# One kernel: attention, ternary feed-forward, context experts and a top-2 mixture; three of four batches change from all experts to the two chosen ones

### What is the reference?

```python
x = x + relative_attention(layernorm(x), ctx)        # 16 heads, 77 keys per batch
x = x + bitlinear_ffn(layernorm(x))                  # ternary weights, width 512
x = x + context_experts(layernorm(x), ctx, ctx)      # gelu, 77 wide
x = x + _L1_ffn_ref(layernorm(x), ...)               # below; E=8 experts, K=2, D=128, H=256

def _L1_ffn_ref(x, rw1, rb1, rw2, rb2, ew1, eb1, ew2, eb2):
    t = x.reshape(b * f, d)
    logits = jax.nn.silu(t @ rw1 + rb1) @ rw2 + rb2
    vals, idx = jax.lax.top_k(logits, K)
    rows = jnp.arange(t.shape[0])[:, None]
    masked = jnp.full_like(logits, -jnp.inf).at[rows, idx].set(vals)
    w = jax.nn.softmax(masked, axis=1)
    eh = jax.nn.silu(jnp.einsum('td,edh->teh', t, ew1) + eb1[None])
    eo = jnp.einsum('teh,ehd->ted', eh, ew2) + eb2[None]
    y = t + jnp.einsum('te,ted->td', w, eo)
    return y.reshape(b, f, d)
```

### What was edited?

For the first three batches the experts no longer run over all tokens. The first two batches form one set, the third another. The router's choices give every token two destination rows, grouped by expert, each expert's part padded to a whole tile of 128 rows: 24 tiles for the set of two batches, 16 for the set of one. TensorE counts ranks with a triangular matrix of ones, VectorE makes row numbers. GpSimd writes the token rows to an HBM scratch by indirect DMA, 24 in all. For each of the 40 tiles it gathers the weights of the tile's expert (both layers and the first bias, 128 rows of 514 words) into a ring of eight. SyncE reads four tiles at once, TensorE transposes them, and a `k` step does two tiles: four full-precision matmuls of 128 columns a tile, Silu with the gathered bias, and the result goes to a second scratch. GpSimd gathers two rows for each token (24 DMAs), and VectorE adds them with their weights. The fourth batch runs all experts as before. The scratch is filled with zeros early, the values of the attention are held for two batches at a time instead of four, and the order list is a new one. The order list, moves of buffers and the tables of constants are left out here; the code is shifted left.

```diff
+SETS = ((0, 1), (2,))
+NTS = [GT * 2 * len(s) + E for s in SETS]
+TB = [sum(NTS[:s]) for s in range(len(SETS))]
+QS = [n // GT for n in NTS]
+PB = [b // 2 for b in TB]
+QB = [sum(QS[:s]) for s in range(len(SETS))]
+SET_OF = {g: s for s, gs in enumerate(SETS) for g in gs}
+DENSE = GROUPS - 1
+ST = GT * max(len(s) for s in SETS)
+WR = 8
+WCOLS = 2 * HID + 2
+EHR = 4
...
+xs_dram = [nc.dram_tensor(f"xs_scratch{i}", [NTS[i] * P, D], F32, kind="Internal").ap() for i in range(len(SETS))]
+ys_dram = [nc.dram_tensor(f"ys_scratch{i}", [NTS[i] * P, D], F32, kind="Internal").ap() for i in range(len(SETS))]
...
+sp.wait_ge(zeros_made, 1)
+for s in range(len(SETS)):
+    for i in range(0, NTS[s], 2 * GT):
+        n = min(2 * GT, NTS[s] - i)
+        sp.dma_start(xs_dram[s][P * i:P * i + P * n, :].rearrange("(a p) m -> p a m", p=P),
+                     yg[:, :, :, :].rearrange("p k t m -> p (k t) m")[:, 0:n, :]).then_inc(zeros_out, 16)
...
+        sp.wait_ge(full7, use7["pv", GT * (b - VR) + GT - 1] + 1)
+    rows = scratch[b].rearrange("n j m -> (n j) m")
...
+def xl_step(sq):
+    s, q = sq
+    k = QB[s] + q
+    sp.wait_ge(sc_done[s], 16 * 2 * GT * len(SETS[s]))
+    if k >= 2:
+        sp.wait_ge(full6, quad_use[k - 2] + 1)
+    sp.dma_start(xs[:, k % 2, :, :], quad_rows(xs_dram[s], q)).then_inc(x_in[k % 2], 16)
+def ys_step(sq):
+    s, q = sq
+    k = QB[s] + q
+    sp.wait_ge(ky_act, 2 * (k + 1))
+    sp.dma_start(quad_rows(ys_dram[s], q), yo[:, k % 2, :, :]).then_inc(y_out[k % 2], 16)
+def st_step(g):
+    if g == DENSE:
+        sp.wait_ge(acc_done, E)
+    else:
+        sp.wait_ge(ca_done, g + 1)
+    sp.dma_start(out[:, tiles(g), :], x[:, tiles(g), :]).then_inc(stored, 16)
...
+def wg_step(si):
+    s, i = si
+    n = TB[s] + i
+    pool.wait_ge(tid_done, s + 1)
+    if n >= WR:
+        pool.wait_ge(k2_pe, (n - WR) // 2 + 1)
+    nc.gpsimd.indirect_dma_start(wring[:, n % WR, :], None, d["wexp"], bass.IndirectOffsetOnAxis(tid[:, s, i:i + 1], 0)).then_inc(w_in[n % WR], 16)
+def sc_step(s):
+    pool.wait_ge(pos_done, s + 1)
+    if s == 0:
+        pool.wait_ge(zeros_out, 16 * sum(-(-n // (2 * GT)) for n in NTS))
+    for g in SETS[s]:
+        for k in range(2):
+            for i in range(GT):
+                c = ST * k + hot_tiles(g).start + i
+                nc.gpsimd.indirect_dma_start(xs_dram[s], bass.IndirectOffsetOnAxis(posi[:, s, c:c + 1], 0),
+                                             group(xk, g)[:, i, :], None).then_inc(sc_done[s], 16)
+def cg_step(g):
+    s = SET_OF[g]
+    last = QB[s] + QS[s]
+    for r in range(2):
+        pool.wait_ge(y_out[r], 16 * quads_before(r, last))
+    if g:
+        pool.wait_ge(ca_done, g)
+    for k in range(2):
+        for i in range(GT):
+            c = ST * k + hot_tiles(g).start + i
+            nc.gpsimd.indirect_dma_start(yg[:, k, i, :], None, ys_dram[s], bass.IndirectOffsetOnAxis(posi[:, s, c:c + 1], 0)).then_inc(yg_in, 16)
...
-def m_step(chunk):
-    g, k = chunk
-    act.wait_ge(e1_done, g * ECH + k + 1)
-    if g:
-        act.wait_ge(e2_done, (g - 1) * E + k // 2 + 1)
-    elif k == 0:
-        for r in range(BR):
-            act.wait_ge(band_out[r], 16 * len(range(r, UNITS, BR)))
-    nc.scalar.activation(ehT[:, k, :], ps[:, e1_bank(g, k), :], ACT.Silu, bias=eb1[:, k:k + 1]).then_inc(eh_done, 1)
+def m_step(k):
+    act.wait_ge(e1_done, k + 1)
+    if k >= EHR:
+        act.wait_ge(e2_done, (k - EHR) // 2 + 1)
+    nc.scalar.activation(ehT[:, k % EHR, :], ps[:, e1_bank(k), :], ACT.Silu, bias=eb1[:, k:k + 1]).then_inc(eh_done, 1)
+def xt_step(sq):
+    s, q = sq
+    k = QB[s] + q
+    act.wait_ge(full6, use6["xt", sq] + 1)
+    if k:
+        act.wait_ge(k1_pe, 2 * k)
+    nc.scalar.copy(xr[:, :, :], bank4(6)).then_inc(out6, 1)
+def k_step(sp_):
+    s, p = sp_
+    k = PB[s] + p
+    if 2 * p < NTS[s]:
+        act.wait_ge(k1_pe, k + 1)
+        if k >= 2:
+            act.wait_ge(k2_pe, k - 1)
+        for n in (2 * k, 2 * k + 1):
+            for c in range(2):
+                last = nc.scalar.activation(hr2[:, k % 2, n % 2, c, :], h_bank(n, c), ACT.Silu, bias=wring[:, n % WR, 2 * HID + c:2 * HID + c + 1])
+        last.then_inc(ks_act, 1)
+    if p:
+        k -= 1
+        act.wait_ge(k2_pe, k + 1)
+        if k >= 4:
+            act.wait_ge(y_out[k // 2 % 2], 16 * (k // 4))
+        nc.scalar.copy(yo[:, k // 2 % 2, 2 * (k % 2):2 * (k % 2) + 2, :], view(ps[:, 3, 0:2 * P], P)).then_inc(ky_act, 1)
...
+    if g in SET_OF:
+        nc.vector.tensor_tensor(mb[:, hot, :], EQ[:, 0, hot, :], EQ[:, 1, hot, :], ALU.add).then_inc(hot_done, 1)
...
+    nt = GT * len(SETS[s])
+    n, tiles_of = nt * E, NTS[s]
+    k = use7["rk", s]
+    dve.wait_ge(full7, k + 1)
+    nc.vector.tensor_copy(rks[:, 0:n + E], ps[:, 7, 0:n + E]).then_inc(out7, 1)
+    dve.wait_ge(out7, k + 1)
+    wide8 = lambda a: a.unsqueeze(1).to_broadcast([P, E, E])
+    link(nc.vector.tensor_tensor(view(cmp3[:, 0:E * E], E), rks[:, n:n + E].unsqueeze(2).to_broadcast([P, E, E]), wide8(iota128), ALU.is_gt))
+    link(nc.vector.tensor_reduce(out=cnt, in_=view(cmp3[:, 0:E * E], E), axis=AX.X, op=ALU.add))
+    link(nc.vector.tensor_tensor(view(cmp3[:, 0:E * E], E), view(tri, E), wide8(cnt), ALU.mult))
+    link(nc.vector.tensor_reduce(out=endi, in_=view(cmp3[:, 0:E * E], E), axis=AX.X, op=ALU.add))
+    link(nc.vector.tensor_tensor(base8, endi, cnt, ALU.subtract))
+    link(nc.vector.scalar_tensor_tensor(rank[:, 0:nt, :], base8.unsqueeze(1).to_broadcast([P, nt, E]), float(P), view(rks[:, 0:n], E), ALU.mult, ALU.add))
+    for c in range(2):
+        last = nc.vector.tensor_tensor(picked[:, c, 0:nt, :], EQ[:, c, 0:nt, :], rank[:, 0:nt, :], ALU.mult)
+    link(last)
+    for c in range(2):
+        last = nc.vector.tensor_reduce(out=pos[:, ST * c:ST * c + nt], in_=picked[:, c, 0:nt, :], axis=AX.X, op=ALU.add)
+    link(last)
+    for c in range(2):
+        last = nc.vector.tensor_copy(posi[:, s, ST * c:ST * c + nt], pos[:, ST * c:ST * c + nt])
+    last.then_inc(pos_done, 1)
+    link(nc.vector.tensor_tensor(view(cmp3[:, 0:tiles_of * E], E), endi.unsqueeze(1).to_broadcast([P, tiles_of, E]),
+                                 iotaT[:, 0:tiles_of].unsqueeze(2).to_broadcast([P, tiles_of, E]), ALU.is_le))
+    link(nc.vector.tensor_reduce(out=te[:, 0:tiles_of], in_=view(cmp3[:, 0:tiles_of * E], E), axis=AX.X, op=ALU.add))
+    link(nc.vector.tensor_scalar(te[:, 0:tiles_of], te[:, 0:tiles_of], float(E - 1), float(P), ALU.min, ALU.mult))
+    nc.vector.tensor_scalar(tid[:, s, 0:tiles_of], te[:, 0:tiles_of], pcol, None, ALU.add).then_inc(tid_done, 1)
+def ca_step(g):
+    dve.wait_ge(yg_in, 16 * 2 * GT * (g + 1))
+    dve.wait_ge(out7, use7["rb", g] + 1)
+    for k in range(2):
+        for i in range(GT):
+            t = GT * g + i
+            last = nc.vector.scalar_tensor_tensor(x[:, t, :], yg[:, k, i, :], prk[:, g, k, i:i + 1], x[:, t, :], ALU.mult, ALU.add)
+        if k == 0:
+            link(last)
+    last.then_inc(ca_done, 1)
...
+def rk_step(s):
+    nt = GT * len(SETS[s])
+    below, every = rankw[:, 0, :], rankw[:, 1, :]
+    pe.wait_ge(hot_done, SETS[s][-1] + 1)
+    free7("rk", s)
+    for i in range(nt):
+        where = ps[:, 7, E * i:E * i + E]
+        nc.tensor.matmul(where, below, mb[:, i, :], start=True, stop=(i == 0))
+        for j in range(i):
+            nc.tensor.matmul(where, every, mb[:, j, :], start=False, stop=(j == i - 1))
+    for i in range(nt):
+        last = nc.tensor.matmul(ps[:, 7, E * nt:E * nt + E], every, mb[:, i, :], start=(i == 0), stop=(i == nt - 1))
+    last.then_inc(full7, 1)
+def xt_step(sq):
+    s, q = sq
+    k = QB[s] + q
+    pe.wait_ge(x_in[k % 2], 16 * (k // 2 + 1))
+    free6("xt", sq)
+    for i in range(GT):
+        last = nc.tensor.transpose(ps[:, 6, P * i:P * i + P], xs[:, k % 2, i, :], ident[:, :])
+    last.then_inc(full6, 1)
+def k_step(sp_):
+    s, p = sp_
+    k = PB[s] + p
+    if 2 * p < NTS[s]:
+        pe.wait_ge(out6, use6["xt", (s, p // 2)] + 1)
+        if k:
+            pe.wait_ge(ks_act, k)
+        for n in (2 * k, 2 * k + 1):
+            pe.wait_ge(w_in[n % WR], 16 * (n // WR + 1))
+            for c in range(2):
+                last = nc.tensor.matmul(h_bank(n, c), wring[:, n % WR, P * c:P * c + P], xr[:, n % GT, :], start=True, stop=True)
+        last.then_inc(k1_pe, 1)
+    if p:
+        k -= 1
+        pe.wait_ge(ks_act, k + 1)
+        if k:
+            pe.wait_ge(ky_act, k)
+        for n in (2 * k, 2 * k + 1):
+            for c in range(2):
+                last = nc.tensor.matmul(y_bank(n), hr2[:, k % 2, n % 2, c, :], wring[:, n % WR, HID + P * c:HID + P * c + P], start=(c == 0), stop=(c == 1))
+        last.then_inc(k2_pe, 1)
+def m_step(k):
     if k == 0:
-        pe.wait_ge(tl_done, g + 1)
-    if g == 0 and k in (0, ECH // 2):
-        pe.wait_ge(sp_done, 1 + k // (ECH // 2))
-    if (g, k) == (1, 1):
-        pe.wait_ge(acc_done, E)
-    if j:
```

(167 more changed lines are left out.)

67 lines of the change are left out of this document (34 added, 33 removed).

### What does the profiler show before the change?

How to read it: one execution, slowest core, us unless ns; L and a number is a source line. 1 busy time by engine, 2 the same in 40 slices (tenths; PEclk the granted TensorE clock), 3 DMA queues, 4 the chain that set the end, 5 groups by cost and what they waited for, 6 DMA issues and landing times.

```text
span 433.9 us, 8426 instructions
## 1 busy us (share of the span) xinstructions
PE 380.8 (88%) x3034; PEld 277.0 (64%) x3034; DVE 290.5 (67%) x863; ACT 227.8 (53%) x435; POOL 124.6 (29%) x104
## 2 busy tenths in 40 slices
PE   9989898998999999878777786699887799999996
PEld 7686345544566665647535564579665578788896
DVE  1588334258577886969878889857878676455344
ACT  1435356566385545646546756954238655653321
POOL 0040050028256773623333645220431301030000
PEclk9989999999999999969987988999989999999999
DMA  7706356999996895478004000000000000000000
GB/s 271 286 14 182 106 188 219 284 243 219 274 261 157 159 243 211 124 139 144 2 3 191 2 0 1 2 0 2 2 18 7 2 2 2 2 24 2 2 24 26
DMA packets 58263, 43.78 MB, mean 101 GB/s; under 512 B 36711, under 2 KB 47471, under 8 KB 57966
## 3 DMA queue, kind: packets, MB, share of 16 engines
q1 hardware_dynamic: 50968, 38.98, 34.4%
q10 hardware_dynamic: 6869, 4.23, 3.3%
q0 software_dynamic: 384, 0.03, 0.1%
HBM read 21.28 MB, written 21.92 MB: 100 GB/s over the span
## 4 chain that ended last, share of the span: by engine, by line
PE 69%; DVE 14%; ACT 7%; issue 5%; POOL 2%; ACTq 2%; DVEq 0%
PE ps L1178 14%; PE ps L1017 9%; PE ps L991 7%; PE ps L1055 6%; PE ps L975 3%; PE ps L970 3%; PE ps L1161 3%; PE ps L1039 3%; PE ps L1163 2%; PE ps L1162 2%; PE ps L1019 2%; PE ps L923 2%; ACT RP L615 2%; DVE RM L807 1%; PE ps L933 1%
## 5 line engine op out<-in xcount | busy, mean ns | idle before, releaser
L615 ACT ACTIVATE RP<-ps,RL 128x512 f32<-128x512 f32 x64 | 43.5, 686 | 45.2 <-PE ps L1163 44.8
L1178 PEld LDWEIGHTS ps<-RE,RP 128*128 128x128 f32 x512 | 62.2, 197 | 4.6 <-issue 2.2
L889 DVE SCALAR_TENSOR_TENSOR x<-ps,RL,x 128x128 f32<-128x128 f32 x128 | 36.0, 345 | 43.2 <-PE ps L1178 41.6
L1178 PE MATMUL ps<-RE,RP 128*128 128x128 f32 x512 | 64.0, 281 | 0.8 <-ACT RP L615 0.8
L427 POOL TENSOR_TENSOR RS<-RS,mx 128x1232 f32<-128x1232 f32 x16 | 36.1, 2254 | 73.4 <-DVE mx L731 73.4
L1017 PE MATMUL ps<-keysA,qT 128*128 128x512 f32 (+1 forms) x96 | 46.5, 568 | 0.2 <-ACT RT L525 0.2
L991 PE MATMUL ps<-RP 64*64 64x140 f32 x1024 | 41.1, 288 | 4.7 <-ACT RP L504 2.0
L991 PEld LDWEIGHTS ps<-RP 64*64 64x64 f32 x1024 | 29.4, 132 | 24.7 <-issue 20.7
L431 POOL TENSOR_TENSOR RS<-RS,fac 128x1232 f32<-128x1232 f32 x16 | 36.0, 2248 | 24.6 <-DVE fac L741 23.9
L1055 PEld LDWEIGHTS ps<-outV,RT 128*128 128x128 f32 (+1 forms) x320 | 39.9, 203 | 2.5 <-issue 1.9
L1055 PE MATMUL ps<-outV,RT 128*128 128x128 f32 (+1 forms) x320 | 41.3, 287 | 0.2 <-issue 0.2
(11 more groups left out here) (153 smaller groups left out, 702.3 us busy)
## 6 DMA issues: line engine op xcount, KB each, us to landing
skew_scratch<-RP SPq DMA_DIRECT2D x64, 280.0 KB, 3.9
RS<-skew_scratch SPq DMA_DIRECT2D x32, 308.0 KB, 5.8
vo_scratch<-RW ACTq DMA_DIRECT2D x1, 2464.0 KB
outV<-vo_scratch SPq DMA_DIRECT2D x4, 576.0 KB, 5.7
x<-in_x SPq DMA_DIRECT2D x4, 256.0 KB, 8.9
RE<-in_ew SPq DMA_DIRECT2D x1, 1024.0 KB, 4.9
RP<-in_ew SPq DMA_DIRECT2D x1, 1024.0 KB, 7.1
out<-x SPq DMA_DIRECT2D x4, 256.0 KB, 2.3
```

Of the source, the lines that this page charges most:

```text
L615: nc.scalar.activation(ehT[:, k, :], ps[:, e1_bank(g, k), :], ACT.Silu, bias=eb1[:, k:k + 1]).then_inc(eh_done, 1)
L889: last = nc.vector.scalar_tensor_tensor(x[:, t, :], ps[:, e2_bank(g, e), D * k:D * k + D], weights(g)[:, k, e:e + 1], x[:, t, :], ALU.mult ...
L1178: last = nc.tensor.matmul(ps[:, e2_bank(g, e), D * k:D * k + D], ehT[:, 2 * e + i, P * k:P * k + P], ew2[:, 2 * e + i, :], start=(i == 0), ...
```

### How fast was the old version?

| | |
|---|---|
| median of 3 runs (lowest, highest) | 435.29 us (434.93 to 435.5) |
| the profiled execution | 435.68 us, span 433.9 us |
| mean granted TensorE clock | 0.96 |
| PE busy | 380.8 us, 88% |
| DVE busy | 290.5 us, 67% |
| ACT busy | 227.8 us, 53% |
| POOL busy | 124.6 us, 29% |
| DMA | 43.78 MB, 58263 packets |
| chain that ended last | PE 69%, DVE 14%, ACT 7%, issue 5% |

### What was predicted before the run?

TensorE was taken to bound the kernel where the change acts: -76 us of expert matmuls, +36 us tiles, +4 us transposes and a few us ranking leave -32 us, about 403 us; +12 us GpSimd waiting gives 415 us, range 396 to 442.

### Did it help?

The kernel now needs 2.8% more time.

| | before | changed |
|---|---|---|
| median | 435.11 us (433.74 to 435.5, 4 runs) | 447.06 us (446.09 to 447.61, 4 runs) |
| profiled span | 433.9 us | 445.4 us |
| mean granted TensorE clock | 0.96 | 0.895 |

The ratio is 1.0278, with a 95% interval of 1.0249 to 1.0307: the changed kernel is 12 us slower, where 20 us faster were forecast. The time lies outside the range of the prediction (396 to 442 us).

The account below looks back on a forecast made before the run.

Parts of the forecast that it names:

- the dropped matmuls: Expert matmuls from about 284 us to the end: dropping 24 of 32 steps takes 76 us off TensorE, the bound there.
- 44 us of matmuls: Sorted path on TensorE: 40 tiles +36 us, ten groups of four transposes +4 us, a few us of ranking products.
- 12 us of exposed waiting for GpSimd: From near 300 us, the part of GpSimd's transfer time not hidden beside batch four's feed-forward and dense experts: +12 us.
- GpSimd as the danger: Ranking, scatters and gathers form a chain before each tile's first matmul: 88 indirect transfers, 90 to 105 us from near 300 us.
- The opposite case: Indirect transfers at 1.5 us make GpSimd pace the end after 300 us, about 447 us; slower had chance 0.27.
- ScalarE and VectorE off the end: In the changed kernel both engines lose about as much work as they get and do not set the end.

### Why was the prediction wrong?

**Main cause: the dropped matmuls were priced at their own length, as if TensorE alone set the time.** The forecast was: 24 of 32 expert steps of 3.2 us go (-76 us), the sorted path puts 44 us of matmuls in their place, so TensorE gives 32 us and the kernel falls from 435 to 403 us, plus 12 us of exposed waiting for GpSimd, 415 us. The step that failed is the first one, that TensorE bounds the kernel there and the -76 us come off the time. The kernel before without these 24 steps, and with nothing in their place, took 406.67 us: a gain of 29 us, not 76. Its TensorE was idle for 79.5 us instead of 53.1, and the matmuls that stayed became 20 us longer. From 240 us on its waits for VectorE grew from 9.9 to 36.7 us. Between 300 and 370 us its granted clock was 0.50 where it had been 0.95:

```profile
300.00:370.00 70.00, 60.33 (x400) 47.95 (x400) 50.53 (x213) 37.74 (x62) 14.75 (x17) 0.95 0.01 5
```

```profile
300.00:370.00 70.00, 39.73 (x144) 23.24 (x145) 38.48 (x166) 23.41 (x36) 15.54 (x17) 0.50 0.02 8
```

The first row is the kernel before, the second the same without the 24 steps (after the stretch and its length: busy us of TensorE with its records; the granted clock is third from the end). At 86% busy, 60.3 of 70 us, TensorE looks like the bound. But the feed-forwards, context experts and routers of the batches are a chain through TensorE, VectorE and ScalarE, and part of the expert matmuls lay in its gaps. Of the whole chain that ended last VectorE holds 23% in the kernel without the 24 steps and 14% in the kernel before, TensorE 59% and 69%.

**The path that was added costs more than the dropped work gave.** The changed kernel with its whole sorted path taken out took 411.35 us. With the sorted path, its transfers made plain ones between fixed rows and issued by SyncE, it took 431.22 us. That is +20 us, against 44 us forecast for its matmuls: TensorE's busy time grew by 28.3 us and its idle time fell by 10.1, so they too fill gaps. With the real indirect transfers it took 447.06 us (+16 us). So from 435 us: -29 for the dropped experts, +5 for the new order and buffers (hardly clear of the runs' spread), +20 for the sorted tiles, +16 for GpSimd's issue: 447 us. The first three come to about -4 us, where the forecast had -32. Of the 32 us between the forecast of 415 and the 447 us measured, 28 lie in this sum and 4 in GpSimd's part.

**GpSimd as the danger: right in kind, and nearly right in size.** The forecast took an estimated 90 to 105 us of GpSimd for 88 indirect transfers, 12 us of it exposed. The trace has one each 1.25 us, 110 us in all, and with plain transfers in their place the kernel is 16 us faster. Forty more such transfers that nobody waits for cost 44 us (one run), so GpSimd has next to no slack. Taking only the 40 weight gathers off GpSimd gave 7 us (439.85 us): TensorE still waits 11.8 us for sorted rows, which are read back only after the scatters of their set, 16 in a row in the first. With all transfers plain that wait is 5.3 us. Narrowing the gathered weight rows from 514 to 32 words left the time at 446.75 us, so it is the number of the transfers, not their bytes.

**The opposite case was given with the right time, and that is in part luck.** It said 447 us if an indirect transfer costs 1.5 us and GpSimd paces the end: 300 us, 132 us of transfers and 15 us of other work. The price was 1.25 us, which makes 425 us by the same sum. GpSimd also stood waiting at times (2.11 us for a free slot of the weight ring ahead of the gather at 358.75 us), and with none of these transfers on GpSimd the kernel still takes 431 us: at the forecast price for the matmuls it would have been near 403.

**ScalarE and VectorE off the end: wrong in effect.** They lose about as much work as they get, as forecast (ScalarE 227.8 to 223.9 us busy, VectorE 290.5 to 278.9 us). But VectorE's steps set the chain once TensorE's filler is gone: in the kernel without the 24 steps the transposes of normalized tokens wait 12.2 us for VectorE, where it was 3.3 us. The waits for ScalarE from 240 us on hardly changed (12.2 to 12.8 us).

**What stays open.** How the loss in TensorE's waits and the loss in its clock divide is known as a balance (26 and 20 us) and not as two causes; a lower clock also makes the chain itself longer, and no run holds the clock up in the kernel without the 24 steps. Unused matmuls put into the stretch before the first scatter raised its clock from 0.63 to 0.88 and left the time at 448.18 us, but took 30.5 us of TensorE themselves, so what the clock alone is worth is not known; the later stretch, from 300 us on, was not tried. The shares 29, 5, 20 and 16 us hold for this sequence of kernels, and each carries the spread of its runs (1.5 to 4.6 us from the lowest to the highest of a kernel); the kernel before itself took 434.55 us beside one half of the runs and 435.82 us beside the other. In the version with plain transfers SyncE issues them in its own order, which may hold some of them up. An order that puts the weight gathers ahead of the gathers of finished rows was not tried either.

### What carries over to other kernels?

Before taking work off a busy engine, ask what it would do in its place: run the kernel with the work simply left out, and take that time, not the sum of the durations, as the first estimate of what a replacement can gain. Here it was 407 us, so the replacement had some 28 us to spend, and it spent 40. Price an indirect transfer by its count on GpSimd (1.25 us for 128 rows, whatever their width), and lay these counts on the timeline from the moment at which the indices exist, the scatters that everything waits for above all.

### What did the hardware show?

- An indirect transfer of 128 rows held GpSimd 0.95 us with 0.30 us to the next, for rows of 512 bytes and of 2,056 bytes, and for scatter and gather alike. Small direct transfers from GpSimd stood 0.51 us apart.
- The cost of GpSimd's issues was not symmetric: 40 more cost 44 us (one run), 40 fewer gave 7 us, 88 fewer gave 16 us.
- With 76 us of matmuls taken away the rest of TensorE's work became 20 us longer. The granted clock from 300 to 370 us was 0.50, where it had been 0.95, and transposes with a median of 273 ns had one of 421 ns.
